# A new order of the steps on every engine in the second layer of a two-layer attention kernel

**Profile.** The page is one execution under the profiler, slowest core; times in us unless marked ns, Lnnn a source line. Parts: engine busy times, 40 slices in busy tenths (PEclk is TensorE's granted clock), DMA queues, the critical chain, the costliest instruction groups (busy, mean ns, idle before and its releaser), DMA issues.

```text
span 1069.1 us, 21031 instructions
## 1 busy us (share of the span) xinstructions
PE 945.4 (88%) x7159; PEld 808.6 (76%) x7159; DVE 560.1 (52%) x1231; ACT 497.1 (46%) x1257; POOL 539.3 (50%) x654
## 2 busy tenths in 40 slices
PE   6999999999823699999999999999999989787776
PEld 4777777777612699999999999999999978554544
DVE  3888888888769223433223223322322313679882
ACT  3666666666642233333333333333333324666663
POOL 2333333333325455555565565555556532578883
PEclk9999999999955799999999999999999998999998
DMA  5434343433217521222221221222222244122201
GB/s 142 142 111 152 100 153 101 156 103 135 80 22 203 148 41 30 41 37 35 41 40 31 41 40 32 40 40 33 39 41 36 35 91 118 43 76 90 90 33 35
DMA packets 74709, 80.11 MB, mean 75 GB/s; under 512 B 12752, under 2 KB 69904, under 8 KB 74480
## 3 DMA queue, kind: packets, MB, share of 16 engines
q1 hardware_dynamic: 58704, 60.12, 18.6%
q0 software_dynamic: 15904, 18.66, 11.1%
HBM read 52.51 MB, written 26.25 MB: 74 GB/s over the span
## 4 chain that ended last, share of the span: by engine, by line
PE 60%; DVE 20%; issue 8%; POOL 6%; ACT 5%; DMA 2%; POOLq 0%; SPq 0%; DVEq 0%; ACTq 0%
PE b_H L1269 24%; PE b_Y L1281 23%; DVE a_max L635 5%; DVE a_probs L641 4%; PE a_T L506 2%; ACT a_probs L738 2%; PE a_S L496 2%; PE b_xT L1256 1%; PE c_g_ps L1940 1%; PE c_v_ps L1945 1%; POOL a_rstd L401 1%; PE c_f_ps L1911 1%; DVE a_xin L625 1%; ACT c_xn L1804 1%; DVE c_x L1773 1%
## 5 line engine op out<-in xcount | busy, mean ns | idle before, releaser
L1435 ACT ACTIVATE b_hiddenT<-b_H,b_b 128x128 f32<-128x128 f32 x568 | 162.4, 368 | 331.9 <-PE b_H L1269 331.9
L1269 PEld LDWEIGHTS b_H<-b_rowsT,b_w 128*128 128x128 f32 x2272 | 266.6, 193 | 6.0 <-ACT b_rowsT L1444 2.4
L1269 PE MATMUL b_H<-b_rowsT,b_w 128*128 128x128 f32 x2272 | 267.3, 276 | 1.8 <-ACT b_rowsT L1444 1.8
L1281 PE MATMUL b_Y<-w_sb,b_hiddenT 128*128 x1136 | 256.8, 379 | 0.0
L1227 POOL DMA_INDIRECT ffn_rows<-b_y,scatter_idx x71 | 154.0, 2169 | 193.7 <-DVE b_y L1360 185.2
L1281 PEld LDWEIGHTS b_Y<-w_sb,b_hiddenT 128*128 128x128 f32 x1136 | 210.5, 190 | 25.7
L1356 DVE TENSOR_TENSOR b_y<-b_Y,b_bc 128x256 f32<-128x256 f32 x71 | 30.2, 425 | 324.1 <-PE b_Y L1281 324.1
L1349 DVE COPY b_w<-w_sb 128x2048 f32 x71 | 87.1, 1227 | 37.5 <-issue 26.0
L635 DVE TENSOR_REDUCE a_max<-a_S 128x8 f32<-128x960 f32 x64 | 73.6, 1149 | 26.9 <-PE a_S L496 25.1
L1213 POOL DMA_INDIRECT b_rows<-xn_rows,gather_idx x71 | 73.5, 1035 | 21.5 <-issue 19.7
L744 ACT COPY a_probsT<-a_T 120x512 f32<-120x512 f32 x128 | 69.1, 594 | 28.1 <-PE a_T L506 28.1
(11 more groups left out here) (219 smaller groups left out, 1367.2 us busy)
## 6 DMA issues: line engine op xcount, KB each, us to landing
w_sb<-in_L_ffn_W SPq DMA_DIRECT2D x32, 512.0 KB, 4.5
a_xin<-in_x SPq DMA_DIRECT2D x16, 256.0 KB, 3.0
a_xres<-in_x SPq DMA_DIRECT2D x32, 128.0 KB, 2.0
xn_rows<-a_xn SPq DMA_DIRECT2D x32, 128.0 KB, 2.3
x_rows<-a_x SPq DMA_DIRECT2D x32, 128.0 KB, 2.0
ffn_rows<-shared SPq DMA_DIRECT2D x2, 2048.0 KB, 18.6
c_x<-x_rows SPq DMA_DIRECT2D x16, 256.0 KB, 2.7
c_acc<-ffn_rows SPq DMA_DIRECT2D x16, 256.0 KB, 2.7
```

The costliest lines, as they stand in the source:

```text
L1269: j = pe.matmul(H_ps[i][:, c * P:(c + 1) * P], w1c[i][:, k * HID + c * P:k * HID + (c + 1) * P], xT[:, k * P:(k + 1) * P], start=(k == 0), ...
L1281: j = pe.matmul(y_ps[i][:, 0:D], hT[i][:, c * P:(c + 1) * P], w2_sb[:, bass.ds(e * (HB * D) + c * D, D)], start=(c == 0), stop=(c == HB - 1))
L1435: j = act.activation(hT[i][:, c * P:(c + 1) * P], H_ps[i][:, c * P:(c + 1) * P], ACT.Gelu, bias=b1c[i][:, c:c + 1])
```

**Timings so far.**

| | before |
|---|---|
| device time, median of 3 | 1076.71 us (1071.17 to 1078.43) |
| device time of the profiled execution | 1070.92 us |
| its span | 1069.1 us |
| last matmul of the experts to the end (from 876.5 us) | about 192 us |
| busy in 968 to 977 us, a stretch of 9 us: PE / PEld / DVE / ACT / POOL | 6.52 / 4.36 / 8.11 / 5.68 / 7.43 us |
| busy in 923 to 932 us, a stretch of 9 us: the same | 8.32 / 6.60 / 5.28 / 4.96 / 5.33 us |
| granted PE clock, 870 to 885 / 968 to 977 us | 0.90 / 1.00 |

**Computes.**

```python
# layer 2, the part that the change touches; ctx is ctx_1024[b], 120 x 256
x3 = x2 + layernorm_with_gamma(acc) + beta        # end of layer 1
Q, K, V = layernorm(x3) @ Wq, ctx @ Wk, ctx @ Wv
Z = where(mask == 0, -1e9, Q @ K.T / sqrt(256))
x4 = x3 + softmax(Z) @ V
t = layernorm(x4)                                  # blocks of 32 columns:
s = max(max(abs(block)) / 7.5, 1e-30)
q = nearest_on_fp6_grid(t / s)
out = x4 + (q * s) @ dequantised(weight).T + bias
```

**Modification.** All engines get a new order of steps in a cycle, and there are 22 cycles, from -3 to 18, where there were 20, from -2 to 17. The final part of an item moves one cycle later: the inverse deviation and the normalising of `x4` (n = c - 1 instead of c), the scale back and the product with `wdT` (c - 2 instead of c - 1); the statistics and the centring of `acc` move one earlier (c + 3). Seven contexts are made in front; of the other nine, each cycle turns one, makes the keys of the next and the values of the one behind it. The wait for `tie` stands at its first use, in `round_blocks`. Steps that reuse a buffer get waits of their own. `if exists(n)` moves from the cycle into the steps (lines of that are cut from the diff).

```diff
--- before.py
+++ after.py
...
-        CYCLES = range(-2, B + 2)
-        EARLY = 8
-        def contexts_in(c):
-            return range(EARLY + 2 * (c + 1), EARLY + 2 * (c + 2)) if -1 <= c <= 2 else ()
+        CYCLES = range(-3, B + 3)
+        EARLY = 7
+        def late(n):
+            return EARLY <= n < B
...
         def gpsimd(pool):
-            def inverse_std(g, n):
+            def inverse_std(g, n, used):
                 i = n % 2
+                ge(pool, used, n - 1)
                 pool.wait_ge(g.s_st, g.variance(n))
...
             for c in CYCLES:
-                if exists(c + 1):
-                    inverse_std(N3, c + 1)
-                if exists(c - 1):
-                    add_bias(c - 1)
-                    to_blocks(c - 1)
-                if exists(c + 2):
-                    inverse_std(NA, c + 2)
-                if exists(c - 1):
-                    scale_back(c - 1)
-                if exists(c):
-                    inverse_std(N4, c)
+                scale_back(c - 2)
+                inverse_std(N4, c - 1, s_xn4)
+                inverse_std(N3, c + 1, s_xn3)
+                add_bias(c - 1)
+                to_blocks(c - 1)
+                inverse_std(NA, c + 3, s_x3)
...
                 i = n % 2
+                if n >= 2:
+                    dve.wait_ge(g.s_r, g.inverse(n - 2))
                 for u in range(2):
...
+            def stats_acc(n):
+                dve.wait_ge(s_acc_in[n % RING], loaded(n))
+                stats(NA, acc[n % RING], n)
+            def stats_x3(n):
+                dve.wait_ge(s_x3, n + 1)
+                stats(N3, x3[n % RING], n)
+            def stats_x4(n):
+                dve.wait_ge(s_x4, n + 1)
+                stats(N4, x4[n % 2], n)
             def bounded(n):
...
                 dve.wait_ge(s_z_p, n + 1)
+                ge(dve, s_e, n - 1)
                 dve.scalar_tensor_tensor(out=z[i][:], in0=z_ps, scalar=float(D) ** -0.5,
...
             for c in CYCLES:
-                if exists(c):
-                    bounded(c)
-                if exists(c - 1):
-                    scales(c - 1)
-                if exists(c + 2):
-                    n = c + 2
-                    dve.wait_ge(s_acc_in[n % RING], loaded(n))
-                    stats(NA, acc[n % RING], n)
-                    centre(n)
-                if exists(c):
-                    attended(c)
-                    dve.wait_ge(s_x4, c + 1)
-                    stats(N4, x4[c % 2], c)
-                if exists(c + 2):
-                    n = c + 2
-                    residual(n)
-                    dve.wait_ge(s_x3, n + 1)
-                    stats(N3, x3[n % RING], n)
+                bounded(c)
+                stats_acc(c + 3)
+                residual(c + 2)
+                scales(c - 1)
+                stats_x3(c + 2)
+                attended(c)
+                stats_x4(c)
+                centre(c + 3)
...
                 ge(act, s_v_p, n - 1)
+                ge(act, s_g_p, n - 1)
                 act.copy(ctxT[n % 2][:], ctxT_ps).then_inc(s_ctxT, 1)
...
-            def keep_projected(n):
-                if exists(n + 1):
-                    keep_context(n + 1)
+            def keep_keys(n):
                 act.wait_ge(s_g_p, n + 1)
                 act.copy(gT[n][:], g_ps).then_inc(s_g, 1)
+            def keep_values(n):
                 act.wait_ge(s_v_p, n + 1)
...
             def round_blocks(n):
+                act.wait_ge(s_tie, 1)
                 act.wait_ge(s_vq, n + 1)
...
             load_exp_and_log(nc, act)
-            act.wait_ge(s_tie, 1)
             keep_context(0)
             for n in range(EARLY):
-                keep_projected(n)
+                keep_context(n + 1)
+                keep_keys(n)
+                keep_values(n)
             for c in CYCLES:
-                if exists(c):
-                    exps(c)
-                    keep_probsT(c)
-                if exists(c - 2):
-                    keep_result(c - 2)
-                if exists(c + 1):
-                    normalise_x3(c + 1)
-                if exists(c - 1):
-                    round_blocks(c - 1)
-                if exists(c + 1):
-                    keep_xnT(c + 1)
-                for n in contexts_in(c):
-                    keep_projected(n)
-                if exists(c - 1):
-                    keep_xdT(c - 1)
-                if exists(c):
-                    normalise_x4(c)
+                n = c + EARLY
+                exps(c)
+                normalise_x4(c - 1)
+                if late(n + 2):
+                    keep_keys(n + 2)
+                keep_probsT(c)
+                normalise_x3(c + 1)
+                keep_result(c - 2)
+                if late(n + 3) and n + 3 > EARLY:
+                    keep_context(n + 3)
+                round_blocks(c - 1)
+                keep_xnT(c + 1)
+                if late(n + 1):
+                    keep_values(n + 1)
+                keep_xdT(c - 1)
...
-            def project_context(n):
-                if exists(n + 1):
-                    turn_context(n + 1)
+            def keys(n):
                 pe.wait_ge(s_ctxT, n + 1)
...
                 j.then_inc(s_g_p, 1)
+            def values(n):
+                pe.wait_ge(s_ctxT, n + 1)
                 ge(pe, s_v, n)
...
             for n in range(EARLY):
-                project_context(n)
+                turn_context(n + 1)
+                keys(n)
+                values(n)
             for s, value in past["experts"]:
...
             for c in CYCLES:
-                if exists(c):
-                    turn_probs(c)
-                    weigh(c)
-                if exists(c + 1):
-                    turn_rows(c + 1)
-                if exists(c - 1):
-                    start_result(c - 1)
-                if exists(c + 1):
-                    scores(c + 1)
-                for n in contexts_in(c):
-                    project_context(n)
-                if exists(c - 1):
-                    turn_quantised(c - 1)
-                    linear(c - 1)
+                n = c + EARLY
+                turn_probs(c)
+                linear(c - 2)
+                weigh(c)
+                turn_rows(c + 1)
+                if late(n + 4) and n + 4 > EARLY:
+                    turn_context(n + 4)
+                start_result(c - 1)
+                scores(c + 1)
+                turn_quantised(c - 1)
+                if late(n + 3):
+                    keys(n + 3)
+                if late(n + 2):
+                    values(n + 2)
...
```

More of the change, by code:

```diff
@@ L1656, in gpsimd @@
         def gpsimd(pool):
-            def inverse_std(g, n):
+            def inverse_std(g, n, used):
+                if not exists(n):
+                    return
                 i = n % 2
+                ge(pool, used, n - 1)
                 pool.wait_ge(g.s_st, g.variance(n))
```

**Estimate beforehand.** The prediction took the last phase to be bound in turn by the late front, two contexts a cycle on TensorE, and near-full VectorE: 5.6 + 9 - 1 + 2 = 15.6 us saved, so 1061 us, range 1052 to 1070.

**After the run.** Faster: a run takes 2.5% less time than it did.

| | before | after |
|---|---|---|
| device time, median | 1075.02 us (1071.17 to 1078.43, 4 runs) | 1047.48 us (1045.62 to 1048.97, 4 runs) |
| ratio to before, 95% interval | | 0.9748 (0.9716 to 0.9780) |
| span of the profiled execution | 1069.1 us | 1043.9 us |

The kernel is 2.5% faster, about 27.5 us. The last matmul of the experts ends at 876.53 us before and at 880.90 after, so the second layer takes 192.6 us before and 163.0 after. With x4(n) for the start of VectorE's attention sum of item n, the two traces divide as follows.

A forecast was written before the change was run, and what follows sets the result against it.

The forecast's parts named there:

- The start of the front: Start of the last phase: earlier contexts and one fewer let item 0 be normalised at about 893.8, saving 5.6 us.
- the wait of 8.83 us for the constant: ScalarE's first context copy waits until 880.93 us for the rounding constant, holding back TensorE's contexts; could run at about 876.8.
- one context less: In the front, making one context fewer, with the earlier start, was to bring item 0's normalising forward, 5.6 us together.
- The cycles with contexts: Item 0's normalising to item 3's attention sum: one context a cycle where TensorE waits, 46.0 to some 37, 9 us saved.
- the 9.1 us: Forecast length of each of three cycles with contexts, after 9.5 us to the first attention sum.
- the 1 us given back for three more cycles with contexts: The next three cycles get contexts they did not have before, costing 1 us.
- The later cycles: Next 12 items, 105.8 us at 8.82 each: x4's norm no longer stands between two VectorE steps; 2 us saved.
- VectorE's own steps sum to some 8.4 us a cycle: Limit given for the later cycles' gain: VectorE's steps alone fill some 8.4 us of each cycle.
- GpSimd's loop ... is about 8.7 us long: Limit on the later cycles' gain: GpSimd's loop of norm, blocks, rounding and scale back takes about 8.7 us.
- The strongest way to the other side: ScalarE's and GpSimd's new orders lengthen the item loop 1.4 us over 15 cycles: 21 us lost against 15 gained, 1082 us.
- The tail: From the last attention sum to the end: keeps its 17.8 us, no gain.

**Why the prediction was right in direction and too small.**

The kernel became 27.5 us faster because three changes add up, and the runs price each. VectorE's new order alone takes 7.5 us off the kernel before (1074.02 to 1066.53 us). The contexts, seven in front and one a cycle in parts, take a further 11.7 us when added to it (to 1054.87 us), and 13.5 us come back when they alone are undone in the changed kernel (1047.48 to 1060.94 us). The earlier start of the contexts is worth 6.4 us (1053.85 us with the wait for the rounding constant put back at the head). 7.5 + 11.7 + 6.4 = 25.6 us; the other 2 are not more than the intervals allow.

**The start of the front** was forecast at 5.6 us, from the wait of 8.83 us for the constant and one context less. In the two traces the normalising of item 0 comes 22.9 and 18.2 us after the experts' last matmul, 4.7 less. The wait was the right mechanism and the size nearly right. The part on one context less did not come out: ScalarE waited 1.47 us for the keys of the ninth context, whose copy stands ahead of the normalising.

**The cycles with contexts** were forecast at 9 us saved from the normalising of item 0 to the attention sum of item 3 (46.0 us down to 37): 9.5 us to the first sum, then three cycles of 9.1 us. The stretch took 31.5 us, 14.5 less: 7.7 us to the first sum, then three cycles of 7.9 to 8.0. That two contexts at one place made these cycles long was right: with that placement put back they were 10.6 to 11.7 us. The step that failed is the 9.1 us, which charged a context on top of a cycle that was itself put too long. TensorE has 7.65 us of work in a cycle of 7.99 us with a context in it, and put into its gaps the context adds nothing. For the same reason the 1 us given back for three more cycles with contexts never came.

**The later cycles** were forecast to gain 2 us over 12 cycles, and gained 9.1. This is the step that failed by most: the two floors under the cycle, "VectorE's own steps sum to some 8.4 us a cycle" and "GpSimd's loop ... is about 8.7 us long", were both too high. The 8.4 us held the scale step at 0.91 us; that step mostly waits, as its length ends with GpSimd's addition, and it was 0.17 us where the addition was elsewhere. VectorE's steps sum to 7.5 us in the changed kernel. GpSimd's loop takes 7.98 us in it, every step and its 0.47 us wait for the scale step included. In the kernel before it would have taken 8.4 us (an estimate: the cycle of 8.86 us less the 0.48 us by which its gap ahead of the norm of x4 was longer), and no row gives 8.7.

What the forecast did not have is why that gap was there. GpSimd stood idle for 0.56 us until VectorE's statistics of x4 came, behind 1.85 us of VectorE's steps on acc, which these statistics do not need. With these steps elsewhere, and 0.97 us of statistics of x3 in their place, the statistics of x4 come 0.19 us before GpSimd needs them, and GpSimd's own steps beside VectorE's are 0.40 us shorter: 0.48 + 0.40 = 0.88 us in each cycle, 8.86 to 7.98. VectorE's new order alone gave the same 7.98 us in the kernel before, with the same absence of the wait, which shows that it is enough. That the shorter GpSimd steps come from what VectorE does beside them is read from one trace of each kernel; no run tried it by itself. Moving only the addition shortened the scale step by 0.74 us, stretched the centring by 1.02 us and made the kernel 0.44% slower (0.25 to 0.64%), so a shorter scale step alone did not shorten the cycle.

**The strongest way to the other side** was that exponentials ahead of normalising x4 on ScalarE, and scale back ahead of the norms on GpSimd, lengthen the loop. On GpSimd there was nothing to fear: scale back came right ahead of the norm of x4 before the change too, only at the end of a cycle and not at the head of the next. On ScalarE the mechanism is real: with VectorE's old order put into the changed kernel, VectorE waits 1.92 us for the exponentials and the normalising, the cycle is 9.60 us (10.2 at the lower clock), and the kernel takes 1070.59 us, nearly all of the gain lost. In the change it does not bind, because VectorE has the statistics of acc and the residual to do in that time and waits 0.21 us. The prediction weighed the two orders apart; they had to be read together.

**The tail** was forecast to stay at 17.8 us and took 16.6 us. The mean granted clock in it was 0.81 before and 0.90 after, and with VectorE's old order in the changed kernel the tail took 18.1 us at 0.81. So the 1.2 us go with the clock in these traces, and nothing shows that the change gave them. The sum of the trace's terms is 4.7 + 14.5 + 9.1 + 1.2 = 29.5 us in the second layer, against 15.6 forecast.

**What to carry to other kernels.**

When a software pipeline has a fixed cycle, write out the ways over the engines by which one item's step waits for the last item's, and see which of them ends last. Then look for steps that sit on that way only because the order put them there: 1.85 us of independent work taken off VectorE's way and 0.97 put in brought the statistics of x4 0.94 us earlier, and the cycle lost 0.88, until GpSimd's own steps were the bound. Side work in a full pipeline costs what it delays, not what it takes: two contexts in one place cost 2.6 to 3.7 us a cycle, one context in parts cost nothing in the changed kernel. Don't take a step's measured length as its work where it may hold a wait, and judge one engine's new order only together with the others'.

**What the runs showed of the hardware that was not expected.**

**Two elementwise engines block each other, step by step.** VectorE's scale step (128x16) takes 0.17 us free and up to 0.91 us when GpSimd's addition (1.27 us alone) runs, and then ends within 0.04 us of it. The centring, with both large inputs in SBUF, goes from 0.88 to 1.90 us against the same addition, which itself takes 1.45 us. The Trainium skill, in "SBUF — State Buffer", section "SBUF: two separate sides", describes an exclusive lock between VectorE and GpSimd that an operation with two SBUF inputs takes part in, and says that the other "fully blocks". The centring and the addition here agree with it: the centring, drawn out to 1.90 us, ends 0.29 us behind the addition (1009.95 and 1009.66 us).

**A lower clock costs time in one cycle and none in the next, by the step that it meets.** In the changed kernel, with a mean granted clock of 0.82 from 1002.55 to 1011.89 us, between the two levels of 1.2 and 2.4 GHz, the slow matmuls are those of the product with `wdT`, and the probabilities' product with the values starts as they end. Timeline of TensorE:

```profile
1007.46 3.47 PE L1959 MATMUL c_f_ps<-c_wdT,c_xdT 128*128 128x256 f32 x8
1010.77 1.03 PE L2029 MATMUL c_o_ps<-c_v,c_probsT 120*128 120x256 f32 x4
```

At full clock the first takes 1.89 us (from 991.40 us). Here it took 3.47, and the cycle 9.34 us. With the wait for the constant put back, four cycles at a mean clock of 0.81 took 9.0 to 9.2 us each. In the kernel before, the stretch from 998.61 to 1007.48 us had a mean clock of 0.84 and lasted 8.87 us, like its neighbours: there the slow steps were the start of the result (1.92 us against 1.02) and the scores (1.52 against 1.12), and the product with `wdT` had its usual 1.99 us. But a later stretch of the same kernel at 0.82 lasted 9.33 us, where the kernel with only the bias addition moved took 7.81 us at the same place at full clock. The windows of these four, the changed kernel first, then two of the kernel before, then the kernel with the addition moved:

```profile
1002.55:1011.89 9.34, 7.25 (x32) 5.41 (x31) 6.91 (x22) 5.80 (x14) 7.39 (x14) 0.82 0.08 29
```
```profile
998.61:1007.48 8.87, 7.39 (x33) 5.08 (x32) 7.65 (x25) 5.12 (x13) 7.30 (x14) 0.84 0.24 75
1041.91:1051.24 9.33, 7.94 (x33) 5.92 (x34) 3.90 (x13) 5.21 (x13) 4.87 (x8) 0.82 0.09 30
```
```profile
1054.47:1062.28 7.81, 6.32 (x32) 4.45 (x32) 3.91 (x14) 5.10 (x13) 4.68 (x8) 1.00 0.10 36
```

So each kernel has a cycle that lost 1.4 to 1.5 us at the lower clock. The changed kernel has the product with `wdT` between the turn of the probabilities and their product, and VectorE waited 1.10 us ahead of its attention sum at 1011.89 us; whether the old place, ahead of that turn, would have spared a cycle of 7.98 us the loss, no run shows, as the later cycles of the two runs with the old place and the short cycle had a mean clock of 1.00. What made the clock fall in one cycle and not in another, no run here tells.
